# The squares of the first up-projection: from GpSimd to VectorE

## The diff under test

The square of the gelu, which in tile k = 0 ran on GpSimd and in all others on VectorE, runs on VectorE in every tile. It is emitted at the same place: behind the gelu of block h, ahead of the next weight piece.

```diff
             setfree(("pool", bank), tge)
             tok_gelu[(k, h)] = tge
-            geng, ginc = ("gpsimd", "g") if k == 0 else ("vector", "v")
+            geng, ginc = ("vector", "v")
             b.wait(geng, tge)
             usewait(geng, ("gsq", h % 3))
             tgs = b.emit(geng, lambda E, h=h: E.tensor_tensor(
```

## The program it belongs to

```python
def _absmean_core(W):
    gamma = jnp.mean(jnp.abs(W)) + EPS
    Ws = W / gamma
    Wq = jnp.sign(Ws) * jnp.minimum(jnp.round(jnp.abs(Ws)), 1.0)
...
# recurrence block
r = sigmoid(einsum('btd,ed->bte', x, W_r)); i = sigmoid(einsum('btd,ed->bte', x, W_i))
log_a = 8.0 * r * log_sigmoid(lambd);  a = exp(log_a)
b = sqrt(maximum(1.0 - exp(2.0 * log_a), 0.0)) * (i * x)
h_t = a_t * h_(t-1) + b_t
...
# feed-forward block, W_fc 4096 x 1024, W_proj 1024 x 4096
h = einsum('btd,hd->bth', x, absmean(W_fc))
h = gelu(h)
h = layernorm(h, ln_w, ln_b)
y = einsum('bth,dh->btd', h, absmean(W_proj))
...
x = x + attn(layernorm(x));  x = x + ffn(layernorm(x))
```

## The kernel as it stood

| | |
|---|---|
| time before, median of 3 | 2434.68 us (2426.97 to 2434.97) |
| profiled execution, own time | 2434.86 us |
| span of its slowest core | 2432.9 us |
| PE busy | 1534.3 us, 63% |
| DVE busy | 977.9 us, 40% |
| ACT busy | 617.0 us, 25% |
| POOL busy | 270.7 us, 11% |
| squares L758 on DVE (k = 1 to 7) | 224, mean 426 ns |
| squares L758 on POOL (k = 0) | 32, median 1036 ns |

### Profiler output for the unedited kernel

The page is one execution under the profiler, slowest core; times in us unless marked ns, Lnnn a source line. Parts: engine busy times, 40 slices in busy tenths (PEclk is TensorE's granted clock), DMA queues, the critical chain, the costliest instruction groups (busy, mean ns, idle before and its releaser), DMA issues.

```text
span 2432.9 us, 20080 instructions; the slowest of 8 cores (2416.7 to 2432.9 us)
## 1 busy us (share of the span) xinstructions
PE 1534.3 (63%) x6052; PEld 618.9 (25%) x6052; DVE 977.9 (40%) x1505; ACT 617.0 (25%) x1013; POOL 270.7 (11%) x260
## 2 busy tenths in 40 slices
PE   0334244424584958495849685876678676958597
PEld 0011111101131413142314232322233232423243
DVE  1423522463544244514452444335432544254413
ACT  0165222100232323222322132213322232223220
POOL 1211222320101010101010101001010101010100
PEclk9866667756696979697979788888889797979798
DMA  7554543585131113011302131212121222112103
GB/s 185 141 184 147 181 139 138 178 218 148 37 102 67 37 61 113 34 62 57 104 22 96 44 105 34 95 44 87 52 95 44 66 74 95 44 53 86 61 19 129
DMA packets 103745, 223.67 MB, mean 92 GB/s; under 512 B 34516, under 2 KB 34516, under 8 KB 103640
## 3 DMA queue, kind: packets, MB, share of 16 engines
q1 hardware_dynamic: 91352, 178.34, 22.5%
q0 software_dynamic: 12288, 44.05, 6.2%
HBM read 192.98 MB, written 29.37 MB: 91 GB/s over the span
## 4 chain that ended last, share of the span: by engine, by line
PE 42%; DVE 20%; ACT 13%; DMA 10%; issue 10%; POOL 3%; DVEq 1%; ACTq 0%; POOLq 0%; SPq 0%
PE pool L742 17%; PE pY L487 9%; PE pool L618 6%; DVE t_b L700 3%; DMA xb<-wfct 3%; POOL t_b L695 3%; DMA wp_sc<-qn_buf 2%; PE pS L725 2%; PE pQ L727 2%; DVE tmp L588 2%; DVE ln_bf L590 2%; DVE tmp L284 2%; DVE ln_bf L286 2%; ACT t_a L659 2%; PE pS L461 2%
## 5 line engine op out<-in xcount | busy, mean ns | idle before, releaser
L742 PE MATMUL pool<-ln_bf,wfc_q 128*128 128x512 bf16 x2048 | 517.2, 400 | 145.6 <-DVE ln_bf L286 99.4
L487 PE MATMUL pY<-g_sb,wp_sl 128*128 128x512 bf16 x2048 | 472.5, 392 | 65.2 <-DVE tmp L509 48.1
L742 PEld LDWEIGHTS pool<-ln_bf,wfc_q 128*128 128x128 bf16 x2048 | 207.8, 102 | 427.4 <-issue 211.2
L487 PEld LDWEIGHTS pY<-g_sb,wp_sl 128*128 128x128 bf16 x2048 | 204.8, 100 | 326.9 <-issue 100.0
L758 DVE TENSOR_TENSOR gsq<-g_sb 128x512 bf16<-128x512 bf16 x224 | 95.3, 426 | 388.9 <-ACT g_sb L751 376.6
L751 ACT ACTIVATE g_sb<-pool 128x512 bf16<-128x512 f32 x256 | 152.5, 596 | 361.3 <-PE pool L742 361.2
L618 PE MATMUL pool<-ln_bf,wr_sl 128*128 128x512 bf16 x512 | 161.4, 472 | 114.4 <-DVE ln_bf L590 114.4
L653 ACT ACTIVATE t_r<-pool 128x512 f32<-128x512 f32 x64 | 38.1, 595 | 511.1 <-PE pool L618 511.1
L567 PE MATMUL pS<-xbr,ones_bf 128*128 128x512 bf16 x64 | 30.7, 480 | 210.9 <-DVE sqr L561 210.9
L695 POOL TENSOR_TENSOR t_b<-t_q,ln_bf 128x512 f32<-128x512 f32 x64 | 73.9, 1154 | 775.2 <-ACT t_q L689 758.5
L676 DVE SCALAR_TENSOR_TENSOR t_q<-t_a 128x512 f32<-128x512 f32 x64 | 44.3, 692 | 273.0 <-ACT t_a L664 273.0
(11 more groups left out here) (118 smaller groups left out, 1639.0 us busy)
## 6 DMA issues: line engine op xcount, KB each, us to landing
wp_sl<-wp_sc SPq DMA_DIRECT2D x128, 512.0 KB, 3.8
xb<-x SPq DMA_DIRECT2D x8, 2048.0 KB, 9.2
wr_sl<-wr_sc SPq DMA_DIRECT2D x64, 256.0 KB, 2.9
wi_sl<-wi_sc SPq DMA_DIRECT2D x64, 256.0 KB, 2.7
xb<-wfct SPq DMA_DIRECT2D x32, 512.0 KB, 4.7
xb<-wfct POOLq DMA_DIRECT2D x32, 512.0 KB, 5.2
y<-xb SPq DMA_DIRECT2D x8, 2048.0 KB, 7.9
t_a<-wpt SPq DMA_DIRECT2D x16, 512.0 KB, 5.0
```

The lines of the kernel that those rows point to most:

```text
L487: fn = lambda E, kh=kh, sl=sl, bank=bank, first=(kh == 0), last=last: E.matmul(pY[bank][:, :], wp_sl[:, sl * 2048 + (kh % 16) * 128: sl * ...
L742: fn = lambda E, h=h, d=d, bank=bank: E.matmul(pool[bank][:, :], wfc_q[:, d * H + h * 128: d * H + h * 128 + 128], lnch(d), start=(d == 0) ...
```

## Forecast, written ahead of the run

GpSimd's own program, with squares between its loads, was taken to set the pace; afterwards TensorE might, near 4.3 us a tile. 95 plus 10 us instead of 155.5, less some 3 us given back, led to 2388 us, range 2350 to 2422.

## Timing with the edit

The edit saved 2.1% of the run time.

| | before | after |
|---|---|---|
| time, median | 2434.06 us | 2380.31 us |
| ratio after to before, 95% interval | | 0.9785 (0.9766 to 0.9805) |
| profiled execution, own time | 2434.86 us | 2386.47 us |
| span of its slowest core | 2432.9 us (core 0) | 2384.8 us (core 4) |
| quantisation stage of tile 0, median of eight cores | 191.8 us | 115.8 us |

The account below looks back on a forecast made before the run.

Parts of the forecast that it names:

- the mechanism: First tile's W_fc quantisation: squares leave GpSimd's program, so its loads run ahead as far as four staging slots allow.
- The pace of the loads: W_fc quantisation of the first tile: 4.3 us for 22 tiles plus 10 us draining, 105 instead of 155.5 us.
- VectorE waits for each gelu before it quantises the next piece: Quantisation stage: a longer loop over five tiles, about 16 to 18 us together, or 3.5 us a tile.
- The slower outcome: Quantisation stage: VectorE stuck at a square, loads and sum in series, about 9 us a tile, near 2475 us; slower 0.05.
- The W_proj part gives back some 3 us: W_proj part behind the stage: VectorE's in-order waits for the last eight gelus may give back some 3 us.
- Everything later shifts whole: Behind the W_proj part: all later work moves by the whole gain, with no size of its own.

## Afterwards

### Why the prediction was right

I forecast 2388 us, 47 us less; 2380 us were measured, 52 us less. The direction and the mechanism were right: GpSimd's loads stood behind its squares, and no longer do. That the sum came so close is in part luck, because two of its terms were too small and of opposite sign: the quantisation stage gained 76 us and not 50, the W_proj part behind it gave back 22 and not 3.

**The main cause.** Before, GpSimd's program held, for each pair of weight pieces, a W_fc load, a W_proj load and two squares. A square waits for its gelu, the gelu stands on ScalarE behind the absolute sum, and the sum waits for the W_proj load. The next W_fc load was behind the squares, so loads that needed nothing of all this waited for it: a pair took 14.1 us, and DMA moved 147 GB/s where it moved 263 after the change (core 0, 280 to 350 us). With the squares on VectorE the loads run ahead, a pair takes 7.7 us on the same core, and the stage falls from 192 to 116 us. That it is the place in the program and not the engine or the speed of the square is shown: with all squares left on GpSimd and only its next W_fc load issued ahead of them the stage took 147 us, with its W_proj load ahead too 120 us, and the kernel 2373 us (ratio to before 0.974). The Trainium skill, in Perfetto Trace Analysis, Tensor Engine Instruction (MATMUL, LD_WEIGHTS), says that ScalarE, VectorE and GpSimd are strict first in, first out; the trace agrees: the second square of a pair began at 348.09 us and took 1.04 us, and the W_fc load behind it went out at 349.07 us, 8.8 us behind the W_proj load; 0.57 us lie between the two after the change.

**The pace of the loads, taken as 4.3 us a piece plus 10 us of draining at weight boundaries: the mis-sized term.** It gave 105 us for pieces 9 to 31; 85.1 us were measured between the same loads on the core it was read from, 3.9 us a piece. I had let TensorE at its low level, 1.2 GHz, hold the pace (3.62 us for eight matmuls), and it does not hold it. What ends last now is the W_fc load: the chain is one such load behind the other, since GpSimd issues the W_proj load of a piece only when the piece's W_fc load has landed, and the next W_fc load right behind that. 6.7 us to land and two issues of 0.53 us make the 7.7 us a pair. That TensorE's clock does not set the pace, over the range seen, is shown by the kernel with its last eight squares behind the piece, whose quantisation stage is the same: four of its cores had a mean granted clock of 0.68 to 0.69 there and four 0.77 to 0.80, and all eight took 114 to 116 us. In the changed kernel most blocks' eight matmuls took 1.89 us from 280 to 350 us, at 2.4 GHz, and the mean granted clock was 0.85 of full speed against 0.71 before. TensorE did wait some 5 us at each of two weight boundaries (until 294.25 and 327.24 us), but the loads went on. I also began to count at the first of these loads, at 277.18 us before, which itself had waited for the first square; from the first compare on that core the stage is 75 us shorter, not 50.

**VectorE waits for each gelu before it quantises the next piece: harmless in the quantisation stage.** The wait exists (from 275 to 370 us DVE idled 34 us for it on core 0 and 43 on core 4), but it costs the stage nothing that shows: with the squares on GpSimd and both its loads ahead of them, where VectorE waits for no gelu, the stage took 120 us, not less than the 116 with the wait. That four staged pieces cover it is the likely reason; it was not tried with fewer. The slower outcome, in which both loads and the sum run in series for each piece, did not occur. (Its price of 9 us a piece was the two loads alone; with the sum of 1 us it would have been 10 or more.)

**The W_proj part gives back some 3 us: wrong, it gives back 22.** I named VectorE's waits for the last eight gelus and put them at 3 us without working them out. I had missed the loop that such a wait closes: compare, ternary, two matmuls L375 and L377, eight matmuls, gelu, square, compare, 7.0 to 8.0 us a round; the first seven rounds took 52.6 us on core 0 where they had taken 26.5. With only the last eight squares on VectorE this part took 141 us instead of 119 and the kernel 0.7% longer than before. With those eight back on GpSimd, and the first 24 on VectorE, the part took 117 us and the kernel 0.9686 of the time before, 1% better than the change. With them on VectorE but behind the piece instead of ahead of it, the part took 117 us and the kernel 0.9666 of the time before.

**Everything later shifts whole: right.** 76 us less and 22 us more make 54, and 52 (by the ratio) to 54 (by the medians) were measured at the end.

### What to carry to other kernels

An instruction that waits for another engine holds up all that stands behind it in its engine's program, also loads that have nothing to do with it. So when a slow engine also issues transfers, look at what stands between two of its loads: moving one load ahead of a waiting square was worth 45 us here, moving both 72 us of the stage, and a faster engine for the square was not needed. The same rule judges the engine that receives the work: put the instruction where its input is already there, because 0.43 us of work emitted one place too early cost 22 us over eight blocks.

### What the runs showed of the hardware

In the kernel with all squares on GpSimd and both its loads ahead of them, a compare on VectorE that takes 0.75 us alone took 1.53 us beside GpSimd's square, the ternary step 1.87 instead of 1.28, and two squares 2.90 us instead of twice 1.04. The compare began at 302.64 and ended at 304.17, which is 0.75 us behind the end of a square of 1.04 us that began at 302.17 (303.21), to 0.2 us: it looks like one waiting for the other, not like both being slower. The Trainium skill, SBUF — State Buffer, SBUF: two separate sides, describes that: VectorE and GpSimd share a pair of ports under an exclusive lock, held for the whole instruction. These durations agree. No run shows a clear price in time: this stage took 120 us against 116 in the changed kernel, less than the cores differ among themselves.

With both queues running ahead one core moved 263 GB/s at a DMA share of 0.78, and a W_fc load from GpSimd's queue took 6.7 us to land instead of 5.3, while more loads of half a megabyte were under way at once (four went out between 289.02 and 291.54 us on core 0). The eight cores did not share this evenly. The stage took 115 to 122 us on seven and 132 us on the slowest in the profiled execution of the changed kernel, while before all lay between 189 and 196. From 280 to 350 us the slowest moved 229 GB/s, the quickest 283, before the change all 147 to 157. The spread is not always there: in the kernel with its last eight squares behind the piece all eight took 114 to 116 us for the same stage. What makes one core fall behind stays open; it was also the last to end in that execution (span 2384.8 us, the others 2364.8 to 2373.7).
